# The second and third norm's inverse roots made on VectorE instead of GpSimd, in all batches of the attention stage

**Profiler page.** How to read it: one execution, slowest core, us unless ns; L and a number is a source line. 1 busy time by engine, 2 the same in 40 slices (tenths; PEclk the granted TensorE clock), 3 DMA queues, 4 the chain that set the end, 5 groups by cost and what they waited for, 6 DMA issues and landing times.

```text
span 2896.7 us, 53875 instructions
## 1 busy us (share of the span) xinstructions
PE 2292.6 (79%) x18477; PEld 1637.2 (57%) x18477; DVE 1997.6 (69%) x4497; ACT 1602.2 (55%) x4030; POOL 1266.0 (44%) x1143
## 2 busy tenths in 40 slices
PE   4999999999999999589988888888870376666663
PEld 3766666666666666357766666677660133333332
DVE  4666767677666767567888888888863276666664
ACT  1455555555555555346766676667661266555553
POOL 1001101011001100001677777777778577777777
PEclk8999999999999999778887888788875688888886
DMA  3322322223222232100122111211111133332221
GB/s 87 88 82 75 88 77 82 84 77 87 77 82 85 76 87 80 58 12 24 36 50 52 38 35 43 44 32 31 28 29 17 46 93 86 82 86 73 62 64 28
DMA packets 211237, 178.31 MB, mean 62 GB/s; under 512 B 104151, under 2 KB 189382, under 8 KB 211031
## 3 DMA queue, kind: packets, MB, share of 16 engines
q1 hardware_dynamic: 176151, 158.92, 20.1%
q0 software_dynamic: 34880, 16.62, 3.1%
HBM read 114.99 MB, written 73.50 MB: 65 GB/s over the span
## 4 chain that ended last, share of the span: by engine, by line
PE 25%; issue 23%; POOL 21%; DVE 19%; ACT 7%; DMA 4%; POOLq 1%; DVEq 0%; SPq 0%; ACTq 0%
PE PS L558 20%; POOL slots_scratch L1222 16%; DVE TS L1312 5%; POOL out L1252 4%; DMA out<-OE,IDX 3%; ACT S L968 3%; PE PS L626 3%; ACT PR L968 2%; DVE SB_ L1339 2%; DVE mx L1338 2%; DVE SB_ L1336 2%; PE PS L605 1%; ACT L968 1%; DVE QT L1738 1%; POOL rr L1236 1%
## 5 line engine op out<-in xcount | busy, mean ns | idle before, releaser
L1222 POOL DMA_INDIRECT slots_scratch<-ROW,SLOT x432 | 538.9, 1248 | 129.6 <-issue 129.6
L1252 POOL DMA_INDIRECT out<-OE,IDX x436 | 458.6, 1052 | 151.4 <-issue 117.0
L968 ACT ACTIVATE S<-PS,b2c 128x448 f32<-128x448 f32 (+1 forms) x560 | 316.5, 628 | 143.9 <-PE PS L558 143.9
L1312 DVE SCALAR_TENSOR_TENSOR TS<-S,PA 128x448 f32<-128x448 f32 x448 | 273.9, 632 | 109.2 <-ACT S L968 99.5
L558 PE MATMUL PS<-WQ,XNT 64*119 64x128 f32 x2592 | 298.8, 338 | 19.4
L968 ACT ACTIVATE RX<-R 126x64 f32<-126x64 f32 x436 | 156.3, 429 | 267.5 <-DMA WE<-experts_scratch 267.5
L1209 POOL COPY XB<-XNt 77x128 f32<-77x128 f32 x96 | 31.3, 326 | 603.6 <-PE PS L558 504.9
L558 PE MATMUL PS<-H,w2c 64*128 64x224 f32 x2240 | 289.7, 387 | 0.0
L558 PEld LDWEIGHTS PS<-WQ,XNT 64*119 64x119 f32 x2592 | 221.5, 215 | 106.5 <-PE PS L558 70.8
L1196 POOL TENSOR_TENSOR strs<-st,halfneg 77x8 f32<-77x8 f32 (+1 forms) x25 | 42.1, 1685 | 479.4 <-DVE st L1285 479.4
L558 PE MATMUL PS<-TS,w3c 128*64 128x224 f32 x2240 | 232.5, 354 | 0.0
(11 more groups left out here) (236 smaller groups left out, 5239.6 us busy)
## 6 DMA issues: line engine op xcount, KB each, us to landing
PA<-in_x_pad SPq DMA_DIRECT2D x224, 145.0 KB, 2.9
PB<-in_x_pad SPq DMA_DIRECT2D x224, 116.0 KB, 2.8
WE<-experts_scratch SPq DMA_DIRECT2D x109, 193.5 KB
slots_scratch<-zeros SPq DMA_DIRECT2D x96, 178.5 KB, 2.7
R<-slots_scratch SPq DMA_DIRECT2D x109, 133.9 KB
X<-h_scratch SPq DMA_DIRECT2D x16, 803.2 KB
out<-ROW SPq DMA_DIRECT2D x16, 803.2 KB
h_scratch<-OT SPq DMA_DIRECT2D x112, 112.0 KB, 1.9
```

The costliest lines, as they stand in the source:

```text
L968: return nc.scalar.activation(o, i, f, **kw)
L1222: gp.indirect_dma_start(out=slots_d[:, :], out_offset=bass.IndirectOffsetOnAxis(ap=SLOT[par][:, j:j + 1], axis=0), in_=ROW[par][:, j, :], ...
L1252: gp.indirect_dma_start(out=out_rows, out_offset=bass.IndirectOffsetOnAxis(ap=IDX[q][:, k4:k4 + 1], axis=0), in_=OE[q][:, k4, :], in_offse ...
L1312: ve.scalar_tensor_tensor(TS[0:m, c, :].rearrange("p (r w) -> p r w", w=HW), S[0:m, c, :].rearrange("p (r w) -> p r w", w=HW), 1.0, views( ...
```

**Old kernel.**

| what | value |
|---|---|
| median of 3 runs | 2909.7 us (2907.43 to 2911.97) |
| profiled execution, its own time | 2898.77 us |
| its span | 2896.7 us |
| VectorE busy, whole kernel | 1997.6 us (69%) |
| GpSimd busy, whole kernel | 1266.0 us (44%) |
| TensorE busy, whole kernel | 2292.6 us (79%) |
| scatter to the slots, 432 issues | 538.9 us, 1248 ns each |
| power of the second norm on GpSimd, 16 | 74.7 us, 4671 ns each |
| one batch period in the steady part | 58 us |

**Task.**

```python
# h: (16, 3213, 64) tokens: 3136 of a convolution-like token mix, 77 of a text encoder
h = h + attn(layernorm(h))         # norm 1 (two nested ones): x -> rmsnorm(layernorm(x))
# attn ends in:  out = rmsnorm(out @ w_out + b_out, g_out); return out + x      <- norm 2
# rmsnorm(x, g) = x / max(||x||, 1e-12) * g * sqrt(64)
h = h + ffn(layernorm(h))                                                     # <- norm 3
# ffn routes each token to 1 of 8 experts (argmax of softmax(x @ gate_w + gate_b)),
# at most CAP tokens each, position = running count over all tokens in order;
# relu(x @ w1 + b1) @ w2 + b2, times the probability, NaN and infinity replaced
```

**Change tried.** VectorE gets a helper `inverse_root` that computes the inverse root of a 119x27 tile by shift, subtraction from a constant and three Newton steps: eleven instructions, each waiting for the one before. It is called for the second norm's sum at g = 3 and for the third norm's variance at g = 1; both powers and their hand-overs are gone, and GpSimd issues all 27 scatters of a batch in one run. In the last batch ScalarE squares 18 of the 27 token columns for the third norm's variance, all in one place, and VectorE the other 9. SyncE reads the first four tile numbers and loads the first four expert weights ahead of its wait for the last scatters, and their rows behind it. Only the list of semaphores is cut from the diff.

```diff
@@ -374,6 +374,12 @@
         def first(G, n):
 
             return isinstance(G, int) and G < n
+
+        MOST_ACT = 18
+
+        def is_last(b):
+
+            return isinstance(b, int) and b >= NB
 
         def lagged(b, par, g, n, grp, post1):
 
...
@@ -516,25 +522,34 @@
                 store_h(b, b % 2)
 
 
-            def load_r(i, q):
-
-                tile = sp.value_load(used_d[bass.ds(i, 1), 0:1], min_val=0, max_val=E * TILES_E - 1)
-                e = tile // TILES_E
-                if not isinstance(i, int) or i >= 4:
-                    sp.wait_ge(z["e_o"], i - 3)
+            def tile_number(i):
+                return sp.value_load(used_d[bass.ds(i, 1), 0:1], min_val=0, max_val=E * TILES_E - 1)
+
+            def load_experts(tile, q):
+                sp.dma_start(WE[q][:, :], experts_d[tile // TILES_E]).then_inc(e_in[q], 16)
+
+            def load_rows(tile, q):
                 sp.dma_start(R[q][:, :, :].rearrange("p j c -> p (j c)"),
                              slots_f[bass.ds(tile * (ST * RW), ST * RW)].rearrange("(p f) -> p f", p=SP_)
                              ).then_inc(e_in[q], 16)
-                sp.dma_start(WE[q][:, :], experts_d[e]).then_inc(e_in[q], 16)
+
+            def load_r(i, q):
+                tile = tile_number(i)
+                sp.wait_ge(z["e_o"], i - 3)
+                load_rows(tile, q)
+                load_experts(tile, q)
 
             sp.wait_ge(z["wpk"], 80)
             sp.wait_ge(z["u_out"], 1)
             sp.dma_start(used_d[:, :], TILEI[:, :]).then_inc(z["u_st"], 16)
             sp.wait_ge(z["u_st"], 16)
+            firsts = [tile_number(q) for q in range(4)]
+            for q in range(4):
+                load_experts(firsts[q], q)
             for par in range(2):
                 sp.wait_ge(scat[par], 16 * CH * (NB // 2) + 16)
             for q in range(4):
-                load_r(q, q)
+                load_rows(firsts[q], q)
             with sp.Fori(1, WHOLE // 4) as k:
                 for q in range(4):
                     load_r(k * 4 + q, q)
...
@@ -1076,7 +1091,7 @@
 
                 for j in range(j0, j1):
                     last = fn(SQ3[:, j, :], ROW[par][:, j, 0:C], ACT.Square, bias=ms[:, j:j + 1], accum_out=vv3[:, j:j + 1])
-                if j1 == CH:
+                if j1 in (CH, MOST_ACT):
                     last.then_inc(z["p_v2s"], 1)
 
             def residual(b, par, j0, j1):
...
@@ -1109,7 +1124,7 @@
                         take_y(b, 2 * g - 3)
                     for bq, pq, gq in lagged(b, par, g, 2, grp, post1):
                         copy_q(bq, pq, gq)
-                    if post2 and g == 0:
+                    if post2 and g == 0 and b <= NB:
                         square_h2(par, 13, 20)
                     if pre and g == 1:
                         act.wait_ge(z["f_xc"], b + 2)
...
@@ -1125,7 +1140,7 @@
                         residual(b, par, YP * (g - 2), min(YP * (g - 1), CH))
                     if post1 and g == 6:
                         act.wait_ge(z["p_ms"], b)
-                        square_h2(1 - par, 0, 7)
+                        square_h2(1 - par, 0, 7 if b < NB else MOST_ACT)
 
                     if pre and 2 <= g < 6:
                         copy_x(b + 1, 1 - par, g - 2)
...
@@ -1142,9 +1157,9 @@
                     if pre and g == 6:
                         act.wait_ge(z["f_nk"], b + 2)
                         fn(EM[:, :], memk_s[:, :], ACT.Exp, bias=NK[1 - par][:, :]).then_inc(z["f_em"], 1)
-                    if post2 and g == 0:
+                    if post2 and g == 0 and b <= NB:
                         square_h2(par, 20, CH)
-                    if post1 and g == 6:
+                    if post1 and g == 6 and b < NB:
                         square_h2(1 - par, 7, 13)
 
             all_batches(act, batch)
...
@@ -1225,19 +1240,10 @@
                                           oob_is_err=False).then_inc(scat[par], 16)
 
             def batch(b, par, grp=True, pre=True, post1=True, post2=True):
-                if post1:
-                    pool.wait_ge(z["p_ss"], b)
-                    gp.tensor_tensor(rr2[:, :], vv2[:, :], halfneg[0:CP, 0:CH], ALU.pow).then_inc(z["p_pow"], 1)
                 if post2:
                     pool.wait_ge(z["p_slot"], b - 1)
-                    scatter(b - 2, par, range(0, MOST))
-                if post1:
-                    pool.wait_ge(z["p_v3"], b)
-                    gp.tensor_tensor(rr3[:, :], vv3[:, :], halfneg[0:CP, 0:CH], ALU.pow).then_inc(z["p_pw3"], 1)
-                if post2:
-                    scatter(b - 2, par, range(MOST, CH))
-
-            MOST = 17
+                    scatter(b - 2, par, range(CH))
+
             pool.wait_ge(z["wts"], 16 * CLEARS)
             all_batches(pool, batch)
 
...
@@ -1515,6 +1521,18 @@
                         dve.wait_ge(z["q_tr"], G - 2)
                     ve.tensor_tensor(heads(QN[o], m), heads(QE[o], m), bc(rq[:, 0:m, :].unsqueeze(3), [CP, m, AH, AD]),
                                      ALU.mult).then_inc(z["q_n"], 1)
+
+            tail = Chain(dve, z["tl"], 0)
+
+            def inverse_root(o, v):
+
+                n = nt[:, 0:CH]
+                tail.after(ve.tensor_scalar(o.bitcast(I32), v.bitcast(I32), 1, None, ALU.logical_shift_right))
+                tail.after(ve.tensor_scalar(o.bitcast(I32), o.bitcast(I32), -1.0, MAGIC, ALU.mult, ALU.add))
+                for _ in range(3):
+                    tail.after(ve.tensor_tensor(n, o, o, ALU.mult))
+                    tail.after(ve.scalar_tensor_tensor(n, n, -0.5, v, op0=ALU.mult, op1=ALU.mult))
+                    tail.after(ve.scalar_tensor_tensor(o, n, 1.5, o, op0=ALU.add, op1=ALU.mult))
 
             def max_keys(b, n):
                 w = min(KW, NP * CP - KW * n)
...
@@ -1573,8 +1591,9 @@
                         cp.after(ve.tensor_scalar(fs[:, :], fs[:, :], -1.0 / C, None, ALU.mult))
                     if post2 and g == 1:
                         dve.wait_ge(z["p_v2s"], b - 1)
-                        ve.tensor_scalar(vv3[:, :], vv3[:, :], 1.0 / C, LN_EPS, ALU.mult, ALU.add
-                                         ).then_inc(z["p_v3"], 1)
+                        o = ve.tensor_scalar(vv3[:, :], vv3[:, :], 1.0 / C, LN_EPS, ALU.mult, ALU.add)
+                        tail.after(o)
+                        inverse_root(rr3[:, :], vv3[:, :])
 
                     if pre and g == 0:
                         ve.tensor_tensor(XC[:, :, :], X[1 - par][:, :, :], bc(fs[:, :].unsqueeze(2), BX), ALU.add
...
@@ -1605,7 +1624,6 @@
                         ve.tensor_tensor(XS_[1 - par][:, 1, :], rr[:, 0:CH], fs[:, :], ALU.mult).then_inc(z["f_xs"], 1)
                     if post2 and g == 2:
 
-                        dve.wait_ge(z["p_pw3"], b - 1)
                         ve.tensor_tensor(row2[:, :, C], ms[:, :], rr3[:, :], ALU.mult)
                         ve.tensor_copy(row2[:, :, C + 1], rr3[:, :])
                         ve.tensor_copy(row2[:, :, C + 3], TKN[:, :])
...
@@ -1654,7 +1672,9 @@
                         dve.wait_ge(z["p_yb"], 4 * b)
                         c1.after(ve.reduce_sum(vv2[:, :], SQ2[:, :, :], AX))
 
-                        ve.tensor_scalar(vv2[:, :], vv2[:, :], 1e-24, None, ALU.max).then_inc(z["p_ss"], 1)
+                        o = ve.tensor_scalar(vv2[:, :], vv2[:, :], 1e-24, None, ALU.max)
+                        tail.after(o)
+                        inverse_root(rr2[:, :], vv2[:, :])
                         assert c1.n == POST1, c1.n
                     if pre and g == 4:
                         max_keys(b + 1, 0)
...
@@ -1665,7 +1685,6 @@
                     if pre and g == 5:
                         max_keys(b + 1, 2)
                     if post1 and g == 5:
-                        dve.wait_ge(z["p_pow"], b)
                         dve.wait_ge(z["p_yg"], b)
                         ve.tensor_tensor(Y[:, :, :], Y[:, :, :], bc(rr2[:, :].unsqueeze(2), [CP, CH, CX]), ALU.mult
                                          ).then_inc(z["p_yn"], 1)
...
@@ -1679,6 +1698,13 @@
                         ve.tensor_tensor(LG[:, :, :], XG[1 - par][:, :, :], Y[:, :, C:C + E], ALU.add)
                         ve.tensor_tensor(ms[:, :], fsp[:, :], Y[:, :, C + E], ALU.subtract).then_inc(z["p_ms"], 1)
                         dve.wait_ge(z["p_ms"], b)
+                        if is_last(b):
+                            rest = SQ3[:, MOST_ACT:CH, :]
+                            shape = [CP, CH - MOST_ACT, C]
+                            tail.after(ve.tensor_tensor(rest, row1[:, MOST_ACT:CH, 0:C],
+                                                        bc(ms[:, MOST_ACT:CH].unsqueeze(2), shape), ALU.add))
+                            tail.after(ve.tensor_tensor(rest, rest, rest, ALU.mult))
+                            tail.after(ve.reduce_sum(vv3[:, MOST_ACT:CH], rest, AX))
                     if pre and g == 6:
                         dve.wait_ge(z["f_nkr"], b + 2)
```

(4 more changed lines are left out.)

**Estimate beforehand.** The prediction took VectorE to set the pace in the attention stage, busy 50.42 of a 58 us batch period. Its terms, 43 - 22 - 1, gave 20 us more: 2930 us, range 2920 to 2940.

**Effect.** Run time went up by 1.7%.

The changed kernel took 2960.9 us (median of 4 runs, 2953.4 to 2965.1) against 2910.8 us before on the same chip: 1.0171 times as long, 95% interval 1.0146 to 1.0196. The profiled execution after has a span of 2956.0 us, 59.3 us more than the 2896.7 us before; the profiled execution before was some 12 us faster than the median of its timed runs, which is why the spans lie further apart than the medians.

A forecast was written before the change was run, and what follows sets the result against it.

The forecast's parts named there:

- The direction, and that the powers on GpSimd delay no steady batch: Attention stage: GpSimd's powers run beside other VectorE work, so removing them gains nothing in steady batches; kernel slower, chance 0.83.
- One root, eleven dependent steps, 2.4 to 2.5 us: Root on VectorE: eleven dependent instructions on 27 elements, about 0.21 us from start to start, some 2.4 to 2.5 us.
- The third norm's root mostly hidden, 0.6 us left: Steady batch: VectorE waits there for ScalarE's square anyway, hiding 1.8 us of the root and leaving about 0.6 us.
- That is 3.1 us in each of 13 full batches: Attention stage: both roots add 3.1 us per full batch, and 2.5 us in the one before: 43 us more.
- The tail, 22 us less: Attention's tail, where GpSimd never rests: without powers the last scatter ends near 2259 instead of 2280.9, 22 us less.
- The assumption that the last slots come before GpSimd needs them: Tail: with roots on VectorE and last squares shared, the last two batches' slots should come before GpSimd needs them.
- Early loads, 1 us: Before the last wait: loading expert weights and tile numbers there gives another 1 us.
- The rival that the prediction named: Steady period: VectorE's 7.6 us outside busy time takes up both roots; only the tail counts, 2887 us; held unlikely, faster 0.08.

**Why the prediction was wrong.**

The main cause of the 50 us: in the attention stage the steady batch period grew from 57.9 to 64.6 us, 75.2 us over 13 batches, against 17.4 us won in the tail and 2.5 us in the experts stage. (These are differences of the profiled executions, which lie 59.3 us apart; the medians lie 50.1 us apart, as the profiled execution before was 12 us faster than its median.) About three fifths of the 75.2 us is the roots' own time on VectorE. The rest, 29.8 us, is TensorE at half clock: the second norm's root stands ahead of the queries that TensorE waits for in mid-batch, TensorE pauses 3.36 us instead of 0.29, its granted clock goes from 1.00 to 0.50 for some 15 us, and its key matmuls and projections then bound the batch. VectorE in turn waits 2.92 us for these key matmuls, where it did not wait before. With the root moved behind those queries and nothing else changed, the clock stayed at 1.00 there in twelve of thirteen batches, the period was 61.5 us, the 13 periods took 29.8 us less, and the kernel 35.7 us more than before instead of 50.1.

Point by point:

- **The direction, and that the powers on GpSimd delay no steady batch: right.** In a steady batch of the kernel before (from 1735.88 us on) VectorE waits 5.7 us in all, 3.7 us for TensorE and 2.0 us for ScalarE, and never for GpSimd.
- **One root, eleven dependent steps, 2.4 to 2.5 us: right for the second norm, short for the third.** The second norm's root measured 2.48 us, steps of 0.19 us that start 0.22 us apart; the third norm's took 2.64 us in the changed kernel, with a second step of 0.40 us. The Trainium skill (VectorE: DVE Perf Modes, the section on the TRN2 errata) gives an fp32 `tensor_tensor` of N elements as (N + 151) / 0.96 ns, from which an estimate for 27 elements is 185 ns, most of it the fixed part. The trace agrees: the `tensor_tensor` steps of the roots take 0.19 us.
- **The third norm's root mostly hidden, 0.6 us left: nearly right in size.** In the changed kernel the reduction behind it comes 0.8 us later, counted from the period's first write of NKR. With this root alone on VectorE, and GpSimd's 27 scatters in one run, five periods took 58.8 to 59.0 us, 0.9 us more than before, but seven took 59.7 to 62.1 us, five of them with a fall of the clock in mid-batch. The prediction had no such falls; whether the root or the scatters' order brought them isn't shown.
- **"That is 3.1 us in each of 13 full batches": the step that failed.** It priced the roots as if all other engines went on at their old speed, each waiting a little. The work alone costs 3.6 us per period (61.5 with the second root out of TensorE's way), so the term was half a microsecond short; and where the root was put it cost another 3.1 us in most periods through TensorE's clock. With the 3.3 us more of the batches ahead of these 13, the loss was 78.5 us where the prediction had 43. The prediction looked at what VectorE waits for. It didn't ask who waits for VectorE at the place of the insertion, nor what the granted clock does in that stretch.
- **That it is the clock and not VectorE's work** shows best in the kernel before with a useless root added at that place: its periods with the clock held took 60.4 us, 2.5 us more than before, and those with a fall 61.9 to 65.8 us, on the same code; in two that were compared, of 60.5 and 63.1 us, VectorE was busy the same 52.6 us. GpSimd works there as in the kernel before, so its order of scatters isn't the cause of these falls. The Trainium skill (TensorE: Matmul & The Clock Gate, the section on HAM oscillation) describes this pattern, in which a wait between bursts of matmuls sends the array back to half its clock, so that each next burst starts slow. By that rule the added pause is the dangerous part. The traces agree as far as the clock was 0.50 behind the pauses of 3.36 and 2.78 us, but it also fell behind waits of 0.74, 0.75 and 0.87 us, so the measurements say that a long pause isn't needed here.
- **The tail, 22 us less: right in mechanism, 4.6 us too large.** It measured 17.4 us. The 2.2 us between the third last batch's slots and GpSimd's first power were read rightly (2140.94 to 2143.10). The assumption that the last slots come before GpSimd needs them missed by one batch: GpSimd waited 2.43 us for the second last batch's slots, on whose way VectorE sat idle for 6.83 us until ScalarE's exponential. The other 2.2 us are the 1.1 us between slots and first scatter and somewhat slower scatters.
- **Early loads, 1 us: 2.2 us.** From the last scatter to the first normalisation of the experts stage it took 3.70 us instead of 5.91. In all kernels with the early loads it is 3.7 us, and 5.7 us in the kernel before with the useless root, which lacks them.

The rival that the prediction named, that VectorE's idle time would take up both roots, didn't come about: the wait of 1.87 us around the third root went, but the three waits for TensorE stayed (1.73, 0.55 and 1.42 us before and after), and the clock added a new one of 2.92 us.

What stays open is why the clock falls after a certain pause and not after another of the same length: with the third root alone it fell after a wait of 0.74 us and held after one of 0.75 us, and with the second root later it held twelve times behind waits of 0.87 to 0.98 us and fell once behind 0.87 us. Something other than this wait plays a part that these runs don't separate. In the kernel before with the useless root, the three full batches in which TensorE came late itself, and so waited only 1.2 us, all kept the clock.

**What to carry to other kernels.**

Before work is put on the engine that sets the pace, look for who waits at that very place: 2.5 us ahead of an operand for TensorE brought the period from 58.8 us (third root only, no fall of the clock) to 64.6 us, and the same instructions placed behind it to 61.5 us, which is about what they last. Read the granted clock by stretch, not as a mean; a stage that runs at 1.00 with short waits may be one pause away from 0.50. And treat the steady part and the drain of a pipeline apart: here the same move lost 75 us in one and won 17 in the other, and applied to the tail alone it made the kernel 23.9 us faster.

**What the runs showed of the hardware.**

The clock's fall is not a fixed answer to a pause. The same program, with the same pause added, has periods of 60.4 us and of 65.8 us in one execution, and with the third root alone waits of 0.74 and 0.75 us ended once in 0.50 and once in 1.00. Where the fall in mid-batch covered both groups of key matmuls, these took 1.96 us each instead of 1.07, and VectorE waited 0.3 and 2.9 us for them, in four kernels alike. The pauses at the end of each batch, 4.8 us in the kernel before and 7.4 us with the second root moved there, led to the same fall: with the longer one the clock stayed low for some 18 to 20 us, as before.
